# Gated cross-attention and feed-forward: key products ahead of value products, and later splits of output weights

**Profile.** One profiled execution on the slowest core, in us unless ns is written; L12 is line 12 of the kernel. 1 busy time (PEld: TensorE's weight loads), 2 busy tenths in 40 slices (PEclk: granted clock), 3 DMA queues, 4 the chain that ended last, 5 costly groups with the idle time before them and its releaser, 6 DMA issues. The chain is left out here.

```text
span 1512.7 us, 19337 instructions
## 1 busy us (share of the span) xinstructions
PE 1479.1 (98%) x6944; PEld 1231.2 (81%) x6944; DVE 1078.6 (71%) x1675; ACT 665.8 (44%) x1026; POOL 323.5 (21%) x380
## 2 busy tenths in 40 slices
PE   9989999999899999999999999999999999999999
PEld 9977878777688888888888888887887888878887
DVE  5547667667578777887778877777776876677664
ACT  5676445445634343343433434335543643363221
POOL 1423323232212322023220232200032024200000
PEclk9999999999899999999999999999999999999999
DMA  9778767666453545246562465515255645475443
GB/s 364 258 262 283 230 203 235 207 230 229 174 179 107 168 162 179 76 99 170 160 179 71 104 166 148 139 56 195 84 188 188 219 126 193 144 289 173 166 166 111
DMA packets 170220, 267.74 MB, mean 177 GB/s; under 512 B 24976, under 2 KB 93712, under 8 KB 167824
## 3 DMA queue, kind: packets, MB, share of 16 engines
q1 hardware_dynamic: 124272, 170.03, 36.9%
q0 software_dynamic: 24064, 79.71, 14.5%
q10 hardware_dynamic: 21792, 16.78, 3.4%
HBM read 169.97 MB, written 96.50 MB: 176 GB/s over the span
## 5 line engine op out<-in xcount | busy, mean ns | idle before, releaser
L992 PE MATMUL ps_o<-v_hi,pt_hi 128*128 128x512 f32 x512 | 205.6, 401 | 2.5 <-DVE m_stage L1584 2.5
L992 PE MATMUL ps_s<-m_hi,x_hi 128*128 128x512 f32 x512 | 201.0, 392 | 0.0
L994 PE MATMUL ps_o<-v_hi,pt_lo 128*128 128x512 f32 x512 | 200.1, 391 | 0.0
L994 PE MATMUL ps_s<-m_hi,x_lo 128*128 128x512 f32 x512 | 199.5, 390 | 0.0
L993 PE MATMUL ps_o<-v_lo,pt_hi 128*128 128x512 f32 x512 | 199.5, 390 | 0.0
L993 PE MATMUL ps_s<-m_lo,x_hi 128*128 128x512 f32 x512 | 199.2, 389 | 0.0
L1303 ACT ACTIVATE pt_hi<-ps_t 128x512 fp32r<-128x512 f32 x64 | 38.1, 595 | 252.9 <-PE ps_t L1093 252.9
L1712 DVE TENSOR_TENSOR l_lo<-l_raw,l_hi 128x512 fp32r<-128x512 f32 x168 | 125.1, 789 | 1.1 <-ACT l_hi L1312 1.1
L1648 DVE TENSOR_TENSOR probs<-ps_s,sbias 128x512 f32<-128x512 f32 x64 | 44.1, 689 | 109.8 <-PE ps_s L994 64.7
L992 PE MATMUL ps_o<-r_hi,l_hi 128*128 128x512 f32 x288 | 112.8, 392 | 5.3 <-DVE c_sb L1831 2.0
L1681 DVE SCALAR_TENSOR_TENSOR acc<-ps_o,tanh_g,acc 128x512 f32<-128x512 f32 x128 | 93.0, 745 | 34.5 <-PE ps_o L994 34.4
(11 more groups left out here) (205 smaller groups left out, 3139.1 us busy)
## 6 DMA issues: line engine op xcount, KB each, us to landing
v_scratch<-v_stage POOLq DMA_DIRECT2D x96, 256.0 KB, 4.1
m_scratch<-m_stage POOLq DMA_DIRECT2D x96, 192.0 KB, 5.1
r_raw<-r_scratch SPq DMA_DIRECT2D x18, 1024.0 KB, 8.5
wo_raw<-wo SPq DMA_DIRECT2D x64, 256.0 KB, 3.2
m_raw<-m_scratch SPq DMA_DIRECT2D x64, 256.0 KB
v_raw<-v_scratch SPq DMA_DIRECT2D x16, 1024.0 KB
l_raw<-w SPq DMA_DIRECT2D x64, 256.0 KB, 3.8
wq_ring<-wq_t SPq DMA_DIRECT2D x48, 256.0 KB, 5.4
```

Of the source, the lines that this page charges most:

```text
L992: pe.matmul(ps, w_hi_ap, m_hi_ap, start=first, stop=False, skip_group_check=resumed)
L994: return pe.matmul(ps, w_lo_ap, m_hi_ap, start=False, stop=final, skip_group_check=resumed)
```

**Old kernel.**

- median of 3 runs: 1514.17 us (1512.73 to 1515.05)
- the profiled execution: 1514.56 us, span 1512.7 us
- TensorE (PE) busy: 1479.1 us, 98%
- VectorE (DVE) busy: 1078.6 us, 71%
- ScalarE (ACT) busy: 665.8 us, 44%
- GpSimd (POOL) busy: 323.5 us, 21%
- mean granted TensorE clock: 0.997

**Computes.**

```python
def attention(query, kv, Wq, bq, Wkv, bkv, Wo, bo):     # 32 heads in 8 groups, HDIM 128
    q = (query @ Wq + bq).reshape(B, L, NKV, G, HDIM)
    k_, v_ = jnp.split(kv @ Wkv + bkv, 2, axis=-1)
    scores = jnp.einsum('blkgd,bmkd->bkglm', q, k) * scale
    attn = jax.nn.softmax(scores, axis=-1)
    o = jnp.einsum('bkglm,bmkd->blkgd', attn, v).reshape(B, L, NHEAD * HDIM)
    return o @ Wo + bo

def ffn(x, w12, b12, w3, b3):
    x1, x2 = jnp.split(jnp.einsum('bsk,mk->bsm', x, w12) + b12, 2, axis=-1)
    return jnp.einsum('bsm,nm->bsn', jax.nn.silu(x1) * x2, w3) + b3

# x (4, 512, 1024), ctx_4096 (4, 64, 1024), all float32
x = x + jnp.tanh(g_xattn[0]) * attention(layernorm(x), ctx_4096, Wq, bq, Wkv, bkv, Wo, bo)
x = x + jnp.tanh(g_ffn[0]) * ffn(layernorm(x), w12, b12, w3, b3)
```

**Patch.** In each woven part the key turns now stand ahead of the value turns. In the first phase the splits of the fifth to eighth units of output weights come one head earlier on ScalarE and VectorE. Where part 1 of a step needs more than two units (steps 10 and 11, four each), its splits move: on ScalarE behind the exponential of the step, on VectorE behind the end of the softmax and the accumulation.

```diff
-            parts[n, part] = values[:v] + with_bias(keys[:m])
+            parts[n, part] = with_bias(keys[:m]) + values[:v]
...
# ScalarE
-                    if t >= SH - 2 and turn[3] == MC // 2 - 1:
-                        for unit in wo_units(FIRST)[2 * t - 8:2 * t - 6]:
+                    if SH - 3 <= t < SH - 1 and turn[3] == MC // 2 - 1:
+                        for unit in wo_units(FIRST)[2 * t - 6:2 * t - 4]:
                             split_wo_hi(unit)
...
-                for unit in wo_units(WOVEN.get((n, 1), ())):
+                units = wo_units(WOVEN.get((n, 1), ()))
+                long_row = len(units) > WO_RING // 2
+                for unit in units if not long_row else ():
                     split_wo_hi(unit)
                 if ahead:
                     split_m_hi(i + 1, 0)
...
                 if ahead:
                     split_m_hi(i + 1, 3)
+                for unit in units if long_row else ():
+                    split_wo_hi(unit)
                 if token_step(n):
                     tokens_hi(*token_step(n))
                 products_out(WOVEN.get((n, 1), ()))
...
# VectorE: the same in the first phase, and
                 products_out(WOVEN.get((n, 0), ()))
-                for unit in wo_units(WOVEN.get((n, 1), ())):
+                units = wo_units(WOVEN.get((n, 1), ()))
+                long_row = len(units) > WO_RING // 2
+                for unit in units if not long_row else ():
                     split_wo_lo(unit)
...
                 if n >= 2:
                     accumulate(n - 2, 0)
                     accumulate(n - 2, 1)
+                for unit in units if long_row else ():
+                    split_wo_lo(unit)
                 products_out(WOVEN.get((n, 1), ()))
```

More of the change, by code:

```diff
@@ L1754, in _ @@
                                 split_wo_lo(unit)
-                    if turn[2] >= SH - 2 and turn[3] == MC // 2 - 1:
-                        for unit in wo_units(FIRST)[2 * turn[2] - 8:2 * turn[2] - 6]:
+                    if SH - 3 <= turn[2] < SH - 1 and turn[3] == MC // 2 - 1:
+                        for unit in wo_units(FIRST)[2 * turn[2] - 6:2 * turn[2] - 4]:
                             split_wo_lo(unit)
```

**After the run.** The edit cost 0.98% of the run time.

The changed kernel takes 1529.65 us (median of 4 runs, 1527.35 to 1530.34) against 1513.93 us for the kernel before (median of 4, 1512.73 to 1515.05): ratio 1.0098, interval 1.0082 to 1.0113. The forecast was 1507.0, range 1502.0 to 1512.5.

What follows compares the result with a forecast made beforehand. TensorE was taken to bound the kernel, busy 1479.1 of a 1512.7 us span. Gains of 2.5 us (step 11), 2.0 (first phase) and 3 (other steps) sum to 7.5, giving 1507.0 us, range 1502.0 to 1512.5.

Steps and rivals of the forecast that it cites:

- the term for the steps outside the first phase and step 11: In the other steps, keys first gives VectorE more time before the accumulation and for splits: 3 us off waits of some 9.
- The other way: Values last: ScalarE's copies hold the next exponential and splits, twelve waits of about 1 us, 1519 us; slower by over 0.2%: 0.05.
- In the first phase I took: First phase: splits made one head earlier are ready when TensorE arrives; two waits of 1.8 us go, gaining 2.0 of 3.6.
- At step 11 I forecast: Step 11: splits behind the softmax end the row's matmuls at 413.0, against 417.9; with the clock dropping, 2.5 us gained.

**Why the prediction was wrong.**

**The cause, outright.** The order of the products lost 20.3 us: with the moved splits kept and value products put ahead again the kernel took 1509.37 us, with key products ahead 1529.65. Key products ahead in part 0 alone, the part ahead of the attention, already gave 1529.68. Two waits behind ScalarE's late value copies are shown to be worth 10.4 us of it; the rest is open.

**The step that failed** was the term for the steps outside the first phase and step 11: keys first gives VectorE more time for accumulation and splits, which takes 3 us off waits of some 9. In the sum it counted VectorE's gain and put ScalarE's loss at nothing; measured, the order cost 20.3 us where 3 were to be gained. With values first, ScalarE copies them while TensorE makes the keys; with keys first these copies (1.2 and 0.6 us a pair) end the part. Two things follow, each shown by a run. ScalarE's high halves of output weights come later and VectorE, in its fixed order, stands for them: 56.9 us against 8.2 between 105 and 425 us. Writing these halves ahead of the copies cut that to 6.8 us and the kernel to 1525.23. (The total of this wait alone does not give the time: with keys ahead in part 0 only it was 33.8 us, and the kernel as slow as with 56.9.) And two of the five PSUM banks still hold values when the attention wants them, five waits of 0.9 to 3.0 us; with the values of steps 0 to 9 on the other three banks four of them went and the kernel took 1525.11. Both together took 1519.27 us, and TensorE's idle time fell from 43.5 to 31.0 us, against 30.4 with values first.

The gain itself was partly out of reach. Two waits of TensorE for the accumulation, 1.5 and 1.6 us, stand in steps 3 and 7, and part 1 of these steps has no key product that could go ahead (`WEAVE` has 0 there). With keys ahead in part 1 alone both stayed, 3.1 us together. What keys first did take away are the waits for low halves at the start of steps 2, 6 and 10, 0.6, 0.6 and 1.9 us before.

The Trainium skill, in "PSUM — Partial Sum Buffer", section "Engine vs sequencer instructions", says that the queues of ScalarE and VectorE are strict FIFO. This trace agrees for ScalarE. In step 3 of the changed kernel VectorE had the scores ready for the exponential at 184.32 us; ScalarE stood until 186.32 for the value products ahead of it in its program, and came to the exponential at 194.65:

```profile
183.63 0.69 DVE L1657 TENSOR_TENSOR probs<-probs,row_max 128x512 f32<-128x512 f32 x1
186.32 0.59 ACT L1240 ACTIVATE v_raw<-ps_t 64x512 f32<-64x512 f32 x1 [7.11 <-PE ps_t L994]
194.65 0.63 ACT L1299 ACTIVATE probs<-probs 128x512 f32<-128x512 f32 x1
```

**The other way was named and undersized.** I wrote that ScalarE's copies could hold the next splits and exponentials, a wait of about 1 us in each of twelve steps, 1519 us, and gave slower by over 0.2% 5 in 100. The mechanism was that one. It came not as twelve more waits but as longer ones: 18 waits of TensorE and 32.5 us between 75 and 450 us, against 16 and 22.4 before. And one cost beside it was missing, the clock. The granted clock was at its lower level (0.50 of full, 1.2 GHz against 2.4) for 17.0 us in the changed kernel, against 10.2 before. Windows of the changed kernel, then of the kernel before: us, busy of PE, PEld, DVE, ACT, POOL; PEclk, DMA share, GB/s.

```profile
198.80:205.60 6.80, 5.58 (x13) 4.45 (x14) 4.22 (x7) 0.64 (x2) 1.61 (x3) 0.50 0.45 143
308.00:311.40 3.40, 3.40 (x10) 2.62 (x9) 1.56 (x3) 0.00 (x0) 0.82 (x2) 0.50 0.65 210
424.10:430.90 6.80, 5.78 (x14) 4.55 (x15) 3.70 (x7) 2.36 (x4) 0.54 (x1) 0.50 0.10 39
```

```profile
407.20:417.40 10.20, 5.59 (x13) 4.46 (x14) 7.04 (x10) 4.25 (x8) 2.00 (x4) 0.50 0.21 77
```

Before, TensorE stood through nearly half of that time and was busy for 5.6 us of it; in the changed kernel it was busy for 14.8 us. Three-pass matmuls start 0.43 us apart at the lower level and 0.23 at full clock, so about half of the busy time is extra: 7.4 against 2.8 us, an estimate of 4.6 of the 5.5 us that TensorE is busier. The other 0.9 us were not looked into.

**The moved splits were judged right in kind.** In the first phase I took 2.0 us; both waits of 1.8 us went and step 0 came 3.2 us earlier (2.6 with the moved splits alone). ScalarE, which I called nearly full there, had been busy for 23.6 of the 30 us from 75 to 105. At step 11 I forecast a wait of about 5 us that still drops the clock, and a gain of 2.5; the wait was 4.4, the granted clock fell to 0.50, and the step got 3.4 us shorter (2.9 with values first). What I did not look at was step 10, also a long row, whose splits went behind an accumulation that had been in time: it lost 1.9 us. All the moved splits brought is 3.7 us, 1509.37 against 1513.11.

**What stays open.** With both remedies the median is 9.9 us above values first, of which the profiled spans show 6.4: 0.6 idle and 5.8 busy. By the same estimate the clock is worth 3.2 of the 5.8 (TensorE busy at the lower level for 11.3 us, against 4.8 with values first). That kernel's runs spread over 6 us, and clock and rest were not separated run by run. Key products ahead in part 1 alone cost 10.2 us, though in the full change they add nothing to part 0. Of these, 5.6 us lie in step 0, where eight key products in a row met a wait of 3.8 us for query weights and a lower clock, and 5.2 in steps 1, 5 and 9, behind which TensorE waited 2.4, 2.3 and 2.4 us for low halves. That is read from the trace; no run took either away.

**What to carry to other kernels.**

When two kinds of product alternate on one engine and different engines drain them (copy them out of PSUM), try first the kind whose drain is longest and has behind it what others wait for; the short drain can end the part. Before reordering for one draining engine, write down for each drain what stands behind it in its queue and which banks it still holds at the next stage. A move that helps where a wait is long (6.9 us at step 11) can cost where the same wait was not there (1.9 us at step 10): choose the places by their waits, not by the shape of the row.

**What the runs showed of the hardware.**

The same wait does not always lower the clock. In the changed kernel TensorE stood 3.03 us ahead of 163.03 us and the clock stayed full; with ScalarE's high halves written ahead of its copies it stood 2.9 us in the same place, up to 161.7, and the clock fell. The window 160 to 165 us of that kernel:

```profile
160.00:165.00 5.00, 3.29 (x8) 2.64 (x9) 2.18 (x4) 1.60 (x3) 1.08 (x2) 0.58 1.04 413
```

A matmul that is shown longer need not cost time: read the starts. The first value matmul right behind a key product is shown with 0.58 us and not 0.39, and the next starts 0.42 and not 0.23 us behind it. But it starts only 0.03 us behind the last key matmul, where key matmuls start 0.22 us apart. From the last key matmul to the second value matmul it is 0.44 us, and 0.22 and 0.23 are 0.45: the change from one kind to the other is free here. In the changed kernel:

```profile
185.22 0.38 PE L1035 MATMUL ps_w<-keys_sb,wq_ring 128*128 128x256 f32 x1
185.24 0.58 PE L992 MATMUL ps_t<-wo_hi,values_hi 128*128 128x512 f32 x1
185.66 0.40 PE L993 MATMUL ps_t<-wo_lo,values_hi 128*128 128x512 f32 x1
185.89 0.39 PE L994 MATMUL ps_t<-wo_hi,values_lo 128*128 128x512 f32 x1
```

"issue" in the list of waits can still be a wait for an engine: in the changed kernel the 4.4 us at step 11 end at 425.12, right behind the first `wo_lo` (0.68 us) of a group of four that began at 424.34:

```profile
424.34 2.49 DVE L1613 TENSOR_TENSOR wo_lo<-wo_raw,wo_hi 128x512 fp32r<-128x512 f32 x4
```
